# Another table of places for interleaving the two phases of a two-layer decoder

### What is the reference?

```python
x = _layernorm(x + L0_attn(x))             # selective scan: 512 channels x 16 states over 512 tokens
x = _layernorm(x + L0_xattn(x, ctx))       # 16 heads, 64 context keys
x = _layernorm(x + L0_ffn(x))              # ternary weights, 256 -> 1024 -> 256
x = _layernorm(x + L1_attn(x))             # 4-tap convolution, gate, state = 0.9 state + 0.1 u
x = _layernorm(x + L1_xattn(ctx, ctx, x))  # exp feature map, 16 heads
x = _layernorm(x + L1_ffn(x))              # ternary weights, two layer norms, gelu
```

### What does the change do?

Only the two tables differ. No operation, operand or wait is changed; each engine's stream holds the same instructions in another order.

```diff
-        BESIDE_PREPARE = (11, 0, 9, 0, 9, 10, 10, 77)
-        BESIDE = (0, 2, 1, 2, 0, 2, 3, 1, 2, 1, 1, 2, 3, 1, 0, 0, 1, 0, 1, 3, 1, 0, 2, 1, 1, 1, 0, 0, 0, 0, 1, 1, 0, 0,
-                  2, 2, 1, 1, 0, 7, 5, 0, 2, 0, 2, 3, 1, 2, 2, 2, 0, 2, 1, 2, 1, 0, 2, 2, 4, 0, 2, 2, 0, 1, 1, 0, 1, 0,
-                  1, 1, 3, 0, 0, 0, 2, 1, 1, 1, 3, 0, 0, 3, 2, 0, 2, 2, 0, 0, 0, 2, 1, 0, 3, 0, 3, 5, 0, 0, 2, 1)
+        BESIDE_PREPARE = (5, 0, 8, 6, 12, 28, 30, 37)
+        BESIDE = (0, 2, 1, 1, 0, 3, 4, 0, 1, 1, 2, 4, 1, 1, 0, 1, 1, 2, 3, 1, 0, 0, 2, 0, 0, 0, 0, 0, 0, 0, 0, 1, 0, 7,
+                  0, 0, 0, 0, 4, 0, 0, 2, 1, 7, 1, 8, 2, 2, 0, 3, 0, 0, 2, 1, 0, 5, 2, 0, 1, 0, 1, 1, 0, 0, 0, 0, 3, 1,
+                  2, 0, 2, 1, 1, 0, 5, 0, 0, 0, 3, 0, 0, 3, 1, 1, 1, 0, 0, 1, 0, 2, 0, 0, 3, 3, 3, 6, 2, 0, 0, 0)
```

### What did one profiled run look like?

The page is one execution under the profiler, slowest core; times in us unless marked ns, Lnnn a source line. Parts: engine busy times, 40 slices in busy tenths (PEclk is TensorE's granted clock), DMA queues, the critical chain, the costliest instruction groups (busy, mean ns, idle before and its releaser), DMA issues.

```text
span 1506.7 us, 13014 instructions
## 1 busy us (share of the span) xinstructions
PE 1022.1 (68%) x3595; PEld 551.9 (37%) x3610; DVE 1187.4 (79%) x1832; ACT 592.1 (39%) x866; POOL 553.3 (37%) x465
## 2 busy tenths in 40 slices
PE   5245678646877887546877887455778887359853
PEld 2112235313434545222434545222344555135622
DVE  3599974779999888679999978579999979446456
ACT  2743312374233236374234237265224327241214
POOL 0254640015265446005255446005255446000046
PEclk9567789877889998787989998777899999559855
DMA  9302100130030000130030000230030000000000
GB/s 322 128 28 61 51 18 1 45 114 0 0 112 0 18 1 1 61 114 0 0 112 0 18 1 1 61 113 1 0 92 21 1 18 1 18 0 0 1 1 14
DMA packets 39444, 58.41 MB, mean 39 GB/s; under 512 B 8499, under 2 KB 19829, under 8 KB 39365
## 3 DMA queue, kind: packets, MB, share of 16 engines
q1 hardware_dynamic: 34260, 51.73, 11.1%
q10 hardware_dynamic: 5104, 5.77, 1.2%
HBM read 55.13 MB, written 2.36 MB: 38 GB/s over the span
## 4 chain that ended last, share of the span: by engine, by line
issue 30%; DVE 26%; PE 17%; POOL 16%; ACT 6%; DMA 3%; POOLq 1%; DVEq 1%; SPq 0%; ACTq 0%
DVE G L1145 8%; POOL ring L947 6%; PE Y L406 4%; POOL work L1006 2%; DVE xc L1176 2%; DVE work L1276 2%; DVE xc L1109 2%; POOL work L1007 1%; POOL rs_r L900 1%; DMA bc<-bc_rows 1%; PE R L598 1%; DMA out<-xcur 1%; DVE delta L1128 1%; POOL yacc L952 1%; DVE sh L1304 1%
## 5 line engine op out<-in xcount | busy, mean ns | idle before, releaser
L947 POOL TENSOR_TENSOR ring<-bc,u 128x1024 f32<-128x1024 f32 x128 | 306.0, 2392 | 251.7 <-DVE G L1145 248.3
L406 PE MATMUL Y<-xc,ident 128*128 128x512 f32 x512 | 296.2, 709 | 138.2 <-DVE yacc L1183 79.0
L758 ACT ACTIVATE G<-delta,a_neg 128x512 f32<-128x512 f32 x256 | 169.7, 684 | 359.4 <-DVE xc L1176 359.4
L1145 DVE TENSOR_TENSOR_SCAN G<-G,ring 128x512 f32<-128x512 f32 x256 | 299.2, 1213 | 4.2 <-ACT G L758 4.2
L406 PEld LDWEIGHTS Y<-xc,ident 128*128 128x128 f32 x512 | 104.2, 222 | 278.5 <-issue 127.1
L899 POOL TENSOR_TENSOR rs_r<-mv_r,eps 128x1 f32<-128x1 f32 x80 | 20.4, 255 | 402.8 <-DVE mv_r L1258 402.8
L1176 DVE TENSOR_TENSOR xc<-G,bc 128x1024 f32<-128x1024 f32 x128 | 155.9, 1218 | 6.0 <-PE Y L406 3.9
L624 PE MATMUL R<-ident_h,work 128*128 128x128 bf16 x256 | 26.8, 268 | 81.1 <-ACT work L847 80.5
L365 PE MATMUL G<-bc 128*128 128x512 f32 x128 | 65.7, 662 | 3.2 <-ACT bc L703 2.4
L1334 DVE SCALAR_TENSOR_TENSOR work<-work,R 128x512 f32<-128x512 f32 x32 | 21.9, 685 | 53.0 <-ACT work L858 53.0
L598 PE MATMUL R<-gate_q,work 128*128 128x512 bf16 x56 | 23.2, 491 | 55.8 <-DVE work L1335 53.6
(11 more groups left out here) (230 smaller groups left out, 2225.1 us busy)
## 6 DMA issues: line engine op xcount, KB each, us to landing
bc<-bc_rows SPq DMA_DIRECT2D x64, 512.0 KB, 6.3
bc<-in0T_in ACTq DMA_DIRECT2D x3, 1024.0 KB, 8.2
yacc<-x_in ACTq DMA_DIRECT2D x4, 512.0 KB, 4.2
work<-w_in SPq DMA_DIRECT2D x2, 1024.0 KB, 8.3
delta<-x_in SPq DMA_DIRECT2D x4, 512.0 KB, 3.7
out<-xcur SPq DMA_DIRECT2D x4, 512.0 KB, 4.9
bc<-in0T_in SPq DMA_DIRECT2D x1, 1024.0 KB, 6.6
work<-gate_in SPq DMA_DIRECT2D x1, 1024.0 KB, 8.6
```

Of the source, the lines that this page charges most:

```text
L406: last = PE.matmul(Y[:], ident[:], prod[:, s % 2, i, :], start=at == 0 and i == 0, stop=at == 3 and i == 1)
L758: A.activation(G[:, s % 2 * 2 + i, :], delta[:, j, :], ACT.Exp, scale=a_neg[:, j, n:n + 1]).then_inc(da_ready.sem, 1)
L947: G_.tensor_tensor(ring[:, s % 2, :, :], bc[:, slot:slot + 2, 0, :], u[:, j:j + 1, :].to_broadcast([P, 2, S]), ALU.mult).then_inc(dbu_read ...
L1145: last = V.tensor_tensor_scan(bank, bank, ring[:, s % 2, i, :], 0.0, ALU.mult, ALU.add)
```

### What were the times without the change?

| what | value |
|---|---|
| time, median of 3 (lowest to highest) | 1513.47 us (1502.26 to 1513.71) |
| profiled execution's own time / its span | 1508.56 us / 1506.7 us |
| busy of the span: VectorE (DVE), TensorE (PE), ScalarE (ACT), GpSimd (POOL) | 79%, 68%, 39%, 37% |
| chain that ended last, by engine | issue 30%, DVE 26%, PE 17%, POOL 16% |
| DVE busy in 340 to 380, 380 to 420, 460 to 500 us | 37.68, 39.43, 38.98 of 40 us |
| DVE busy in 300 to 340, 580 to 620, 620 to 660 us | 28.74, 24.87, 28.39 of 40 us |
| L1288, decay scan of SBUF operands (DVE), x16 | 37.8 us busy, mean 2360 ns |
| L1276, convolution tap (DVE), x48 | 41.9 us busy, mean 874 ns |
| L1145, scan step (DVE), x256 | 299.2 us busy, mean 1213 ns |
| L947, product for a scan step (POOL), x128 | 306.0 us busy, mean 2392 ns |

### Did it help?

Run time went down by 1.6%.

| | before | after |
|---|---|---|
| median time, 4 runs each | 1508.65 us | 1486.21 us |
| lowest to highest | 1502.26 to 1513.71 | 1481.18 to 1488.62 |
| span of the profiled execution | 1506.7 | 1482.3 |
| VectorE (DVE) busy | 1187.4 (79%) | 1157.8 (78%) |
| GpSimd (POOL) busy | 553.3 | 552.6 |

The ratio after to before is 0.9835, 95% interval [0.9807, 0.9864]: 1.65% faster. VectorE executes the same 1832 operations, and is busy 29.6 us less; the span is 24.4 us shorter, so VectorE waits 5.2 us more than before.

A forecast was written before the change was run, and what follows sets the result against it. VectorE was taken to bound the kernel, mainly in each round's scan. Net 5 us a round, 15 in three, plus 6 in the preparation: 1513 - 21, about 1492; predicted 1491 us, between 1467 and 1512.

The forecast's parts named there:

- Held operations bound the rounds: Mainly each round's scan: VectorE bounds the kernel, busy 39.43 of 40 us from 380 on, part of that not work.
- The decay scans: Each round: all stand behind one half-step of A, at most the first held; 3 x 2.03 = 6.1 us, less some 1.
- The convolution and the normalisations: Each round: convolution in one block loses one of two stalls, 1.5 to 2 us; last feed-forward normalisation comes free, 1.7.
- What the new places give back: Each round's cost: 1 us at the convolution's start, 2 at five attention steps, 0.5 to 1 where delta meets u's product.
- The preparation: Conversions leave the products, 2.1 us each for two operations, about 0.8 for three more; last moves into the tail; net 6.
- ScalarE's conversion ahead of delta: In the preparation: ScalarE's 4 us of conversion placed ahead of delta gives some of the gain back.

### Why was the prediction right in its total, and where its terms were off?

The prediction was 1491 us, and 1486.21 was measured. The main cause of the outcome is twofold: in the rounds, VectorE operations with two inputs in SBUF, and tensor-scalar ones on SBUF alone, no longer stand beside GpSimd's long products, where they were held (a decay scan took 3.24 us there in place of 1.22); and in the preparation, weight conversion moved into VectorE's waits. The first part is shown by cutting the products from 512 tokens to 32: the old table fell from about 1510 to 1462.49 us, and the new table, at 1477.75, was then 15.3 us slower than the old. The second is shown by putting the old preparation under the new rounds: 1500.60 us, 14 us of the gain lost.

- **Held operations bound the rounds: right.** The prediction said that VectorE sets the pace of a round's scan and that part of its busy time is no work. With the old table, from the first scan operation to the last of round one, the stretch took 172.8 us with long products and 160.5 with short ones, and VectorE's busy time in it 167.4 and 154.8: 12.3 us of time for 12.6 us of held operations. In this stretch VectorE sets the pace and each held microsecond is lost. The Trainium skill (SBUF — State Buffer, section Who interferes with whom) states that a VectorE instruction with two SBUF inputs contends with a GpSimd instruction that reads SBUF, and that the second to start waits for the first to end. The traces agree: a decay scan that began 0.54 us into a product took 3.24 us in place of 1.22 and ended 1.08 after the product's recorded end, about the length of its own work.
- **The decay scans: right.** Three a round at 2.03 us were to be freed, less 1 where the block meets the tail of a product: 15 us in three rounds. Measured: 18.2 us of busy time in the run, less 3.4 at the gate steps, of which the first in a block is now held. Putting only the four steps with these scans back in each round gave 1504.21 us: 15.2 more by the profiled spans and 19 by the ratios to the kernel before, for 13.0 us of VectorE's busy time.
- **The convolution and the normalisations: too small.** 1.5 to 2 us and 1.7 us a round were forecast; the convolution's taps lost 10.1 us and the normalisations 10.3 in the run, 3.4 each a round. The forecast kept one stall at the convolution's first tap, but that tap waited 0.67 us for ScalarE, and the product was nearly over when it began (0.76 us in place of 0.54); and a second normalisation a round, held for 1.5 us before, came free.
- **What the new places give back: too small.** The forecast charged the closed blocks, operations now issued without scan work between them, and the delta steps with 3.5 to 4 us a round: 1 at the convolution's start, 2 at five attention steps, 0.5 to 1 where delta steps now meet GpSimd's product for u. Measured in round one: VectorE's work fell by 9.7 us and the round by 3.9, so 5.8 became waiting: 1.8 in the prologue, 2.2 in the scan, 1.8 behind it. With short products the new table's three rounds are 6.3, 10.1 and 6.0 us longer than the old one's, and 3.2, 4.4 and 3.5 of that lie in the prologues, where the delta steps stand and no closed block of convolution, gate or attention does. So about half of it lies there, outside the closed blocks; that the other half comes from them is not shown. Net of a round: 3.9, 3.1 and 4.4 us, where 5 was forecast.
- **The preparation: too small, and for another reason.** 6 us were forecast, mostly from conversions no longer held. Most of the holding stayed: the two operations of the second conversion now took 3.33 and 3.25 us, as those of the first had before, and VectorE's busy time in the first sequence's stage fell only from 195.1 to 194.2. The gain, 14 us by the ratios and 10.2 to 11.6 by the stage's length, came from moving the first conversion into a wait of the prologue, which became 4.1 us shorter with the same work, and the last one with the constants into the tail, where VectorE waited for TensorE. With only the late steps of the preparation moved the kernel took 1494.01 us, so the late places give about 8 us and the early ones 6. ScalarE's conversion ahead of delta was forecast to cost some of this; the first delta step began 0.84 us later (54.47 to 55.31).

So the total came out well by luck, because two errors cancelled: the preparation gave 14 where 6 was forecast, the rounds 10.6 (the ratio 0.9930 with the old preparation) where 15 was. The sum also started from 1513, the median of three executions of the kernel before; with a fourth it is 1508.65. What remains open is where the order's cost in the rounds lies in full. Putting back the first 14 entries of the rounds took the prologues back by 1.0 to 2.3 us each and gave 1480.43 us, with an interval that overlaps the new table's; VectorE's work in these prologues did not shrink with it, so which wait became shorter is open too. The cost in the scan and attention stretches was not taken apart.

### What carries over to other kernels?

Compare the length of one operation with the same form elsewhere in the trace: VectorE's 1187 us of busy time held 48 that were no work, and it showed only as a second, longer length of the same operation beside GpSimd's product. In a stretch where VectorE sets the pace, place its steps with two SBUF inputs, and the tensor-scalar ones on SBUF alone, together behind a single product, so that at most one is held. But a new order can expose waits that the old interleaving had covered, so judge the order with the holding and without it, and first look for work that can move into a stretch where the engine waits anyway.

### What did the runs show of the hardware?

- The holding acts both ways. Where a VectorE gate step (0.67 us) had begun 0.17 us ahead of it, the product took 2.70 us in place of 2.35; where a delta step had begun 0.16 us ahead, the product for u took 3.26 in place of 2.36. The one that starts second is recorded as longer, not as waiting.
- Reductions and the statistics of the normalisation keep their length beside products (L1304 1.21 us, L1256 0.43 us, in both kernels and inside a product as outside), as do scans with one operand in PSUM (L1145, mean 1213 ns in both kernels); tensor-scalar steps on SBUF alone are held (2.10 us in place of 0.41). The same section of the Trainium skill counts the reduction among those that never contend on this chip and the tensor-scalar forms among those that can; the traces agree.
